# Blank rows behind each expert's rows: from eight indirect scatters on GpSimd to eight register-addressed writes on the sync engine

## The edit

`tail` shrinks from a column for each of 128 partitions (the rows' own numbers added) to one row of eight numbers. The sync engine, after its loads and the write of the spare chunk, waits for `tail`, loads each number into a register and writes `blank` to the 128 rows of `xs` from there. GpSimd no longer does this.

```diff
-        tail = c.sb(ctx, name + "_tail", [P, E], I32)
+        tail = c.sb(ctx, name + "_tail", [1, E], I32)
...
             sp.wait_ge(nulled, 1)
             sp.dma_start(xs[NULL * P:XS_ROWS, :], blank[:]).then_inc(filled, 16)
-            sp.wait_ge(filled, 16)
+            sp.wait_ge(tailed, 1)
+            for e in range(E):
+                end = sp.value_load(tail[0:1, e:e + 1], min_val=0, max_val=NULL * P - P)
+                sp.dma_start(xs[bass.ds(end, P), :], blank[:]).then_inc(filled, 16)
+            sp.wait_ge(filled, 16 + 16 * E)
...
-            nc.vector.tensor_scalar(tail[:], end, consts["slots"][:, 0:1], None, ALU.add).then_inc(tailed, 1)
+            nc.vector.tensor_copy(tail[:], end[0:1]).then_inc(tailed, 1)
...
-            pool.wait_ge(tailed, 1)
-            pool.sem_inc(passed, 1)
-            for e in range(E):
-                pool.indirect_dma_start(out=xs, out_offset=bass.IndirectOffsetOnAxis(ap=tail[:, e:e + 1], axis=0),
-                                        in_=blank[:], in_offset=None).then_inc(gone[e % 4], 16)
             for u in range(4):
-                pool.wait_ge(gone[u], per * ((GROUPS + 3 - u) // 4) + 16 * (E // 4))
+                pool.wait_ge(gone[u], per * ((GROUPS + 3 - u) // 4))
```

## The program it belongs to

```python
# layer 0: the two best of 8 experts for each node
gate_scores = x @ Wg + bg
_, idx = jax.lax.top_k(gate_scores, K)                 # K = 2
mask = jax.nn.one_hot(idx, E, dtype=x.dtype).sum(axis=-2)
h = jax.nn.gelu(jnp.einsum('td,edh->teh', xf, W1) + b1[None], approximate=False)
y = jnp.einsum('teh,ehd->ted', h, W2) + b2[None]
out = jnp.einsum('ted,te->td', y, mf)
...
# layer 1: the best of 8 experts, weighted with its probability
H = jax.nn.gelu(xf @ W1 + b1, approximate=False)
probs = jax.nn.softmax((H @ Wg + bg) / TEMP, axis=-1)
assign = jnp.argmax(probs, axis=-1)
out = sum over e of where(assign == e, probs[:, e:e+1] * (H @ Wd[e] + bd[e]), 0)
```

## Where the time went without the edit

| | us |
|---|---|
| time, median of 3 (lowest, highest) | 4327.06 (4319.71, 4327.37) |
| the profiled execution, time | 4316.41 |
| its span | 4314.6 |
| GpSimd busy | 2290.8 (53%) |
| TensorE matmul busy | 3291.4 (76%) |
| VectorE busy | 2391.3 (55%) |
| row scatters, L952, 147 of them | 141.6 busy, 0.963 each |
| blank scatters, L957, 16 of them | 0.960 each |

### Its profile

How to read it: one execution, slowest core, us unless ns; L and a number is a source line. 1 busy time by engine, 2 the same in 40 slices (tenths; PEclk the granted TensorE clock), 3 DMA queues, 4 the chain that set the end, 5 groups by cost and what they waited for, 6 DMA issues and landing times. The chain is left out here.

```text
span 4314.6 us, 77176 instructions
## 1 busy us (share of the span) xinstructions
PE 3291.4 (76%) x18935; PEld 2528.7 (59%) x18936; DVE 2391.3 (55%) x5998; ACT 897.5 (21%) x2636; POOL 2290.8 (53%) x2253
## 2 busy tenths in 40 slices
PE   5378787878788885699951666666666699978999
PEld 5245454545454475699940444444444389978998
DVE  6677787878887374577764444444444362222222
ACT  0123233333333151122210000000000024432332
POOL 0177777777776447444452777777777600120111
PEclk9689898989899975899975777777777699989999
DMA  2644444454544175222247333333333532321221
GB/s 100 204 126 128 130 128 132 127 133 127 134 129 113 64 209 193 62 65 63 63 150 257 106 105 106 106 106 106 106 106 106 93 116 92 109 89 53 55 55 45
DMA packets 448051, 485.07 MB, mean 112 GB/s; under 512 B 184553, under 2 KB 360730, under 8 KB 447066
## 3 DMA queue, kind: packets, MB, share of 16 engines
q0 software_dynamic: 106192, 274.75, 21.5%
q1 hardware_dynamic: 218352, 107.07, 9.9%
q10 hardware_dynamic: 123290, 100.72, 7.8%
HBM read 388.51 MB, written 93.76 MB: 112 GB/s over the span
## 5 line engine op out<-in xcount | busy, mean ns | idle before, releaser
L1763 POOL DMA_INDIRECT e_rows<-xn,e_rec x832 | 917.8, 1103 | 474.7 <-DMA e_rec<-rec 240.5
L1844 PE MATMUL e_pa<-e_rows,e_pick 128*128 x1928 | 712.8, 526 | 516.7 <-DVE e_pick L1788 507.3
L1763 POOL DMA_INDIRECT e_rows<-y,e_rec x868 | 823.4, 949 | 356.1 <-issue 212.9
L1844 PEld LDWEIGHTS e_pa<-e_rows,e_pick 128*128 128x128 f32 x1928 | 461.2, 259 | 767.9 <-issue 697.1
L1844 PE MATMUL e_pa<-e_msg,e_pick 128*128 128x256 f32 x1856 | 582.6, 440 | 203.0 <-DVE e_msg L1784 201.6
L1844 PEld LDWEIGHTS e_pa<-e_msg,e_pick 128*128 128x128 f32 x1856 | 346.7, 208 | 413.7 <-DVE e_msg L1784 243.7
L1788 DVE TENSOR_SCALAR e_pick<-node_ids,e_rec 128x128 f32 x964 | 296.1, 372 | 474.9 <-SPq L1719 265.7
L2244 PE MATMUL x_po<-w,x_ht 128*128 x1744 | 403.1, 379 | 0.0
L952 POOL DMA_INDIRECT xs<-g_rows,g_place x147 | 141.6, 963 | 456.3 <-DVE g_place L797 374.4
L1541 ACT ACTIVATE so_pick_lo<-iota,so_minus_lo 128x128 bf16<-128x128 f32 x832 | 249.8, 388 | 613.0 <-PE so_py L1556 435.5
L1833 PE MATMUL e_pe<-w_edge,e_attr 64*128 64x256 f32 x1856 | 355.1, 462 | 2.1 <-DVE so_moved L1090 2.1
(11 more groups left out here) (305 smaller groups left out, 4825.5 us busy)
## 6 DMA issues: line engine op xcount, KB each, us to landing
e_attr<-in_attr_pairs ACTq DMA_DIRECT2D x464, 64.0 KB
x_x<-xs SPq DMA_DIRECT2D x56, 258.0 KB
e_rows<-y,e_rec POOLq DMA_INDIRECT x868, 2.7
x_x<-xs SPq DMA_DIRECT2D x106, 130.0 KB
so_ids<-ids_src ACTq DMA_DIRECT2D x64, 208.0 KB
e_rows<-xn,e_rec POOLq DMA_INDIRECT x832
m_r<-ys SPq DMA_DIRECT2D x14, 896.0 KB
w<-in_L_ffn_Wd ACTq DMA_DIRECT2D x8, 1024.0 KB, 5.4
```

Source lines behind the costliest of these rows:

```text
L1763: pool.indirect_dma_start(out=rows[:, u, k], out_offset=None, in_=table, in_offset=bass.IndirectOffsetOnAxis(ap=rb[:, u, k, row_word:row_w ...
L1844: last = nc.tensor.matmul(pa[u % 2][:, 0:D], pick[:, u % 2, k], moving, start=k == 0, stop=k == PAIR - 1)
```

## A guess before measuring

The prediction took GpSimd's scatter queue to end both routing stages. Gains of 10.1 us in layer 0 and 6 to 7, up to 10, in layer 1 summed to 16 to 20 us: 4310 us, range 4302 to 4319.

## On the chip

New time over old: 0.9958, so close to no change.

| | before | after |
|---|---|---|
| time, median of 6 (lowest, highest), us | 4324.44 (4319.55, 4327.37) | 4305.25 (4301.82, 4309.82) |
| span of the profiled execution, us | 4314.6 | 4299.9 |
| tail addresses to first expert load, layer 0, us | 62.57 | 51.77 |
| the same, layer 1, us | 27.98 | 19.20 |

The ratio is 0.9958, 95% interval 0.9949 to 0.9968: 0.42% of 4324.44, 18.2 us (13.8 to 22.1) faster. The two distances of the table add up to 10.80 + 8.78 = 19.6 us. They are the better ruler, since they begin and end inside the stretch that was changed: the spans of the two profiled executions differ by 14.7 us only, because the one of after took 2.6 us more up to layer 0's tail and 2.7 us more between the two stretches, in work that the change does not touch.

The account below looks back on a forecast made before the run.

Parts of the forecast that it names:

- Eight scatters are worth 10.1 us in layer 0.: End of layer 0's routing: eight scatters of 1.26 us leave GpSimd's queue, and the whole 10.1 us is gained.
- In layer 1 the sync engine becomes the last, and 6 to 7 us are gained.: End of layer 1's routing: sync engine's writes end about 3879 us, against GpSimd's last blank landing at 3885.2 before.
- 3864 + 13 + 3: Layer 1's sync engine end: tail addresses at 3863.8 us, up to 13 us of writes, some 2.6 us for landing.
- The sync engine's pace: Both routing stages: 1.2 to 1.6 us for each sync engine write, 10 to 13 us in all.
- Nothing else moves.: Whole kernel: beyond the two routing stages' gains, 16 to 20 us in sum, no other time changes.
- The way to the other side: Sync writes over 3.5 us each: layer 1's stage ends some 10 us later, leaving 4327 us; chance of slower 0.02.

## Looking back

### Why the forecast held, and which of its steps did not

The forecast was 4310 us, within 4302 to 4319, some 17 us under before; measured were 4305.25 us, 18.2 us faster by the ratio. The main cause is the one it gave: GpSimd's chain of transfers ends the routing stage of both layers, and eight indirect scatters were taken out of it. The distance from the last row scatter to the first load of the expert stage fell from 23.1 to 12.35 us in layer 0 and from 19.6 to 10.8 us in layer 1. With the change in layer 0 alone, layer 0's distance was 12.34 us, layer 1's stayed at 19.64 us, and the kernel took 0.2% less than before in place of 0.42%.

**"Eight scatters are worth 10.1 us in layer 0."** Right in mechanism, a little small: 10.8 us. The term left out is GpSimd's DRAIN at the end of the phase, an instruction that runs after its last transfer has landed and before it joins the barrier. Here it takes 0.082 us for each transfer that GpSimd sent in the phase: 8.71 us after 106, 8.06 after 98. Eight fewer give 0.65 us more. With 16 extra scatters sent in layer 1 some 250 us before the end, while GpSimd was idle, it grew there from 4.05 to 5.36 us.

**"In layer 1 the sync engine becomes the last, and 6 to 7 us are gained."** This step failed: GpSimd still ended layer 1's stage, and 8.8 us were gained. (Added up as written, 3864 + 13 + 3 is 3880 and not 3879, and the gain 5 us and not 6 to 7; the forecast's "up to 10" was for writes of 1.2 us, and they took 1.4.) The sync engine's pace had been judged fairly: eight writes took 10.0 us, and it had landed them 14.3 us after the tail addresses stood, where 15 had been forecast. But it was compared with the time at which GpSimd's transfers land, and GpSimd is not done then: its DRAIN takes another 4.05 us, the sync engine's 7 ns. GpSimd reached the barrier at 3875.9 us, the sync engine was ready at 3872.8. With half of layer 1's writes on ScalarE's queue the sync engine was done 3.1 us ahead of GpSimd's landing, and the stage ended 1.5 us later, not sooner.

**"Nothing else moves."** In layer 1 something did. The full 10.8 us were not had there, but 8.8: with both engines writing, the DMA engines were busy for nine tenths and more of most of the stretch, at up to 398 GB/s, and GpSimd's last scatter was waited for 5.0 us instead of 3.1. With the writes held back until all row scatters had landed it was 3.2 us again; with the writes on the sync engine's and ScalarE's queues at once it was 6.5. The Trainium skill states in "DMA: Bandwidth & Descriptors", section "Issuing engines are not separate DMA queues", that transfers started by different engines run on the same 16 DMA engines, and that starting them from several engines saves only the time to initiate them. The traces agree on the shared engines: the second queue, which had no issue time left to save on the path, only made the landings of the blank writes longer (6.1 us against 4.2). Of the change itself they show a little more than the time to initiate, 1.26 us on GpSimd's queue for each scatter: the DRAIN's 0.08 us for each came on top.

That the time came out so near the forecast is in part luck. With nothing in the way layer 1 would have gained 10.7 us, an estimate (the 8.8 measured and the 1.9 by which its last scatter's wait grew), 4 us more than the 6 to 7 forecast, because the time between GpSimd's last landing and the barrier was left out; the full DMA engines, also left out, took 1.9 back. Layer 0's 0.7 us come from the first of the two omissions. That gap was there to be seen: the first load stood 9.5 us after the start of the last scatter in layer 1, and 13.0 us in layer 0, though both had landed some 3 us after that start.

**Engine or form?** The forecast put the whole gain down to the move to the other engine. With the eight writes left on GpSimd but in the direct form, their addresses from registers, 8.2 us of the 19.6 were had (5.1 and 3.1 us in the two layers, ratio 0.9984): a direct write takes GpSimd 0.54 us, an indirect scatter 1.26. The other 11.4 us came only with the writes off that queue. And they need not overlap the scatters: with the sync engine starting only after all of them had landed, 12.4 us stayed, since its writes then run beside GpSimd's DRAIN.

The way to the other side, the sync engine at over 3.5 us a write, was far off: it took 1.3 us in layer 0 and 1.4 in layer 1 (9.34 and 10.04 us for eight). It was also priced against the wrong time: before, GpSimd reached layer 1's barrier at 3885.4 + 4.7 = 3890.1 us, so that a sync engine ready at 3895 would have cost an estimated 5 us there, not 10.

### What to carry to other kernels

Count what an engine still does after its last transfer has landed. Where a phase closes with a barrier, GpSimd came to it late here, by an amount that grew with every transfer it had sent in the phase, up to 8.7 us after 106. Transfers to consecutive rows, which need one address each, were better given to an idle queue, and even left on GpSimd the direct form was cheaper than the indirect one. A further queue gained nothing here: once the DMA engines are full, an earlier write is paid for by the later landing of the one that ends the stage.

### What the runs showed of the hardware

- GpSimd's DRAIN at the end of a phase lasts 0.082 us for each transfer that it sent in the phase, direct or indirect, whenever it landed: 1.768 us after 21, 3.479 after 42, 4.054 after 49, 4.627 and 4.635 after 56, 4.707 after 57, 5.361 after 65, 8.057 after 98, 8.710 after 106, and 0.034 after none. It does not grow without end: 9.28 us after 211, and 9.35 and 9.84 us in the edge stages, with 832 and 868 scatters (7.6 to 9.8 us there over all runs). All of these transfers were of 128 rows, so no run tells a cost for a transfer from one for a row.
- GpSimd takes 0.54 us for a direct transfer of 128 rows with its address from a register, and 0.96 us and 0.30 of issue for an indirect one of as many rows. The register loads for the direct ones ran up to 14 us ahead of the last row scatter.
- The sync engine's register-addressed writes start every 1.10 us when nothing else moves (8.05 us for eight) and every 1.3 to 1.4 us beside GpSimd's scatters.
- Two streams of rows of 2064 bytes, from the sync engine and from GpSimd, kept the 16 DMA engines busy for nine tenths and more of most slices, at up to 398 GB/s: one write then lands in 4.2 us instead of 2.3, and with three queues in 6.1. Whether the DMA engines or the memory behind them set that rate, no run here separates.
